# Four more groups of warm-up products, and another order of the steps on all engines

### What is the reference?

```python
def _quantize(w):
    gamma = jnp.mean(jnp.abs(w))
    return jnp.clip(jnp.round(w / (gamma + EPS)), -1.0, 1.0)
...
    x1 = _bitlinear(x, w1)
    x2 = _bitlinear(x, w2)
    hidden = jax.nn.sigmoid(x1) * x2
    return _bitlinear(hidden, w3)
...
proj = hidden_states @ W_in * mup_vector
z, xBC, dt = jnp.split(proj, [D_SSM, D_SSM + CONV_DIM], axis=-1)
conv = conv_b + sum((conv_w[:, k] * xp[:, k:k + L] for k in range(K)))
xBC = jax.nn.silu(conv)
...
def step(state, inp):
    state = state * dA_t[..., None, None] + (dt_t[..., None] * x_t)[..., None] * B_t[:, :, None, None, :]
    y_t = jnp.einsum('bghps,bgs->bghp', state, C_t)
...
g = y * jax.nn.silu(z)
g = g * jax.lax.rsqrt(jnp.mean(jnp.square(g), axis=-1, keepdims=True) + EPS) * norm_w
out = g @ W_out
...
x = x + 0.5 * _L0_ffn_ref(_layernorm(x, axis=-1), L0_ffn_w1, L0_ffn_w2, L0_ffn_w3)
x = x + _L0_attn_ref(_layernorm(x, axis=-1), ...)
x = x + 0.5 * _L0_ffn_ref(_layernorm(x, axis=-1), L0_ffn_w1, L0_ffn_w2, L0_ffn_w3)
```

### Which lines change?

`KEEP` has 17 groups instead of 13, and the four lists of steps are in another order. No step but the four groups is added and none is taken away, no function is changed. The lists are cut here to the stretches with the largest moves.

```diff
-KEEP = (3,) * 13
+KEEP = (3,) * 17
 ...
 "tensor", its beginning
-        keep.0 keep.1 keep.2 keep.3 keep.4 keep.5 keep.6 T.0.0 keep.7 keep.8 wsum.0.0 wsum.0.1 T.0.1 keep.9
-        keep.10 wsum.1.0 wsum.1.1 keep.11 keep.12 gate.0 gate.1 wsum.2.0 wsum.2.1 gate.2 gate.3 up.0.0 up.0.1
+        keep.0 keep.1 keep.2 keep.3 keep.4 keep.5 keep.6 keep.7 keep.8 keep.9 keep.10 T.0.0 keep.11 keep.12
+        keep.13 keep.14 T.0.1 wsum.0.0 wsum.0.1 keep.15 keep.16 wsum.1.0 wsum.1.1 gate.0 gate.1 gate.2 gate.3
+        wsum.2.0 wsum.2.1 up.0.0 up.0.1 gate.4 up.0.2 up.0.3 up.0.4 up.0.5 T.1.0 T.1.1 down.0.0 down.0.1
 ...
 "vector", its beginning
-        fstats.0 faggr.0 feps.0 fstats.1 faggr.1 fshift.0 feps.1 abs.0.0 fshift.1 abs.0.1 xlo.0.0 thr.0 mark.0.0
-        quant.0.0 mark.0.1 xlo.0.1 quant.0.1 quant.0.2 quant.0.3 thr.1 quant.0.4 mark.1.0 quant.0.5 quant.1.0
-        mark.1.1 thr.2 quant.1.1 quant.1.2 stats.F.1 mark.2.0 aggr.F.1 hid.0.0 hid.0.1 quant.2.0 quant.1.3
+        fstats.0 faggr.0 feps.0 fstats.1 fshift.0 faggr.1 feps.1 fshift.1 abs.0.0 abs.0.1 xlo.0.0 thr.0 mark.0.0
+        xlo.0.1 quant.0.0 mark.0.1 quant.0.1 thr.1 quant.0.2 mark.1.0 quant.0.3 quant.0.4 quant.0.5 quant.1.0
+        mark.1.1 quant.1.1 quant.1.2 thr.2 stats.F.1 quant.1.3 aggr.F.1 mark.2.0 quant.1.4 hid.0.0 quant.2.0
 ...
 "scalar", its beginning, and where the diagonal of D (dmat) leaves and arrives
-        warm fapply.0 xhi.0.0 fapply.1 abs.1.0 xhi.0.1 abs.1.1 abs.2.0 abs.2.1 sig.0.0 sig.0.1 sig.0.2 sig.0.3
+        warm fapply.0 fapply.1 xhi.0.0 xhi.0.1 abs.1.0 abs.1.1 abs.2.0 abs.2.1 sig.0.0 sig.0.1 sig.0.2 sig.0.3
 ...
-        hhi.1.3 sig.1.5 hhi.1.4 t.0.0 t.0.1 hhi.1.5 apply.F.3 sig.2.0 sig.2.1 dmat hhi.2.0 xhi.3.0 hhi.2.1
 ...
+        dt.2.0 dmat dts.3.2 dts.3.3 dts.2.2 dts.3.4 c.2.0 c.2.1 dts.3.5 dts.2.3 dts.3.6 dts.2.4 dts.3.7 c.2.2
 ...
 "gpsimd", the first quarter of the block mask (bmask.0)
-        hlo.3.2 hlo.3.3 hlo.3.4 pow.M.2 hlo.3.5 bmask.0 edge.1.0 pow.M.3 dts.1.14 edge.1.1 xnlo.2.0 xnlo.2.1
-        dts.1.17 dts.2.0 dts.2.1 bmask.1 bmask.2 decay.1 edge.2.0 edge.2.1 edge.3.0 bmask.3 dts.2.14 dts.2.17
+        dts.1.1 hlo.3.3 pow.M.2 hlo.3.4 hlo.3.5 dts.1.14 edge.1.0 pow.M.3 edge.1.1 xnlo.2.0 xnlo.2.1 dts.1.17
+        bmask.0 dts.2.0 dts.2.1 bmask.1 bmask.2 edge.2.0 edge.2.1 edge.3.0 bmask.3 dts.2.14 decay.1 dts.2.17
```

More of the change, by code:

```diff
@@ L90 @@
     "tensor": parsed("""
-        keep.0 keep.1 keep.2 keep.3 keep.4 keep.5 keep.6 T.0.0 keep.7 keep.8 wsum.0.0 wsum.0.1 T.0.1 keep.9
-        keep.10 wsum.1.0 wsum.1.1 keep.11 keep.12 gate.0 gate.1 wsum.2.0 wsum.2.1 gate.2 gate.3 up.0.0 up.0.1
-        gate.4 up.0.2 up.0.3 up.0.4 up.0.5 T.1.0 T.1.1 down.0.0 down.0.1 down.0.2 up.1.0 up.1.1 wnorm.0.0
-        down.0.3 down.0.4 down.0.5 up.1.2 up.1.3 T.2.0 T.2.1 down.1.0 down.1.1 up.1.4 up.1.5 down.1.2 t.0.0
-        t.0.1 up.2.0 down.1.3 up.2.1 down.1.4 T.3.0 down.1.5 T.3.1 up.2.2 up.2.3 dt.0.0 c.0.0 c.0.1 up.2.4
@@ L96 @@
[L96 to L105, removed]
@@ L106 @@
-        down.4.3 up.5.2 up.5.3 down.4.4 up.5.4 down.4.5 down.5.0 up.5.5 down.5.1 down.5.2 down.5.3 down.5.4
-        down.5.5
+        keep.0 keep.1 keep.2 keep.3 keep.4 keep.5 keep.6 keep.7 keep.8 keep.9 keep.10 T.0.0 keep.11 keep.12
+        keep.13 keep.14 T.0.1 wsum.0.0 wsum.0.1 keep.15 keep.16 wsum.1.0 wsum.1.1 gate.0 gate.1 gate.2 gate.3
+        wsum.2.0 wsum.2.1 up.0.0 up.0.1 gate.4 up.0.2 up.0.3 up.0.4 up.0.5 T.1.0 T.1.1 down.0.0 down.0.1
+        down.0.2 up.1.0 wnorm.0.0 up.1.1 down.0.3 down.0.4 down.0.5 T.2.0 T.2.1 up.1.2 up.1.3 down.1.0 down.1.1
@@ new lines @@
+        up.1.4 up.1.5 down.1.2 t.0.0 t.0.1 up.2.0 down.1.3 down.1.4 up.2.1 down.1.5 T.3.0 T.3.1 up.2.2 dt.0.0
+        c.0.0 c.0.1 up.2.3 up.2.4 c.0.2 c.0.3 up.2.5 up.3.0 down.2.0 down.2.1 c.0.4 up.3.1 up.3.2 down.2.2
+        down.2.3 t.1.0 t.1.1 down.2.4 down.2.5 up.3.3 seg.0.0 dt.1.0 up.3.4 X.0.0 X.0.1 up.3.5 X.0.2 down.3.0
+        X.0.3 c.1.0 c.1.1 down.3.1 down.3.2 down.3.3 down.3.4 B.0.0 down.3.5 c.1.2 c.1.3 t.2.0 c.1.4 t.2.1
+        ds.0.0 t.3.0 t.3.1 seg.1.0 dt.2.0 dt.3.0 X.1.0 X.1.1 X.1.2 X.1.3 c.2.0 c.2.1 B.1.0 c.2.2 c.2.3 c.2.4
@@ new lines @@
+        c.3.0 c.3.2 c.3.1 ds.1.0 decays.0 decays.1 c.3.3 c.3.4 c.3.5 decays.2 decays.3 decays.4 decays.5
+        decays.6 decays.7 decays.8 decays.9 ct.2.0 decays.10 decays.11 seg.2.0 decays.12 decays.13 z.3.0
+        decays.14 decays.15 z.3.1 X.2.0 X.2.1 X.2.2 X.2.3 B.2.0 z.3.2 xt.0 ds.2.0 decays.16 decays.17 bg.0
+        decays.18 decays.19 skipx.0 tds.0 yst.0 xt.1 yoff.0 z.3.3 bg.1 diag.0 xt.2 yoff.1 yst.1 tds.1 xt.3
+        skipx.1 turn.0 bg.2 diag.1 yoff.2 out.0 tds.2 yst.2 turn.1 bg.3 skipx.2 diag.2 yoff.3 yst.3 out.1
@@ L108 @@
+        skipx.3 turn.2 diag.3 out.2 T.4.0 turn.3 T.4.1 out.3 up.4.0 up.4.1 up.4.2 up.4.3 tt.0 tt.1 up.4.4 up.4.5
+        down.4.0 down.4.1 up.5.0 up.5.1 down.4.2 up.5.2 down.4.3 up.5.3 up.5.4 down.4.4 down.4.5 down.5.0
+        down.5.1 up.5.5 down.5.2 down.5.3 down.5.4 down.5.5
     """),
     "vector": parsed("""
-        fstats.0 faggr.0 feps.0 fstats.1 faggr.1 fshift.0 feps.1 abs.0.0 fshift.1 abs.0.1 xlo.0.0 thr.0 mark.0.0
-        quant.0.0 mark.0.1 xlo.0.1 quant.0.1 quant.0.2 quant.0.3 thr.1 quant.0.4 mark.1.0 quant.0.5 quant.1.0
@@ L132 @@
-        hid.5.2 hid.5.3 hid.5.4 hid.5.5 res.4 res.5
+        fstats.0 faggr.0 feps.0 fstats.1 fshift.0 faggr.1 feps.1 fshift.1 abs.0.0 abs.0.1 xlo.0.0 thr.0 mark.0.0
+        xlo.0.1 quant.0.0 mark.0.1 quant.0.1 thr.1 quant.0.2 mark.1.0 quant.0.3 quant.0.4 quant.0.5 quant.1.0
+        mark.1.1 quant.1.1 quant.1.2 thr.2 stats.F.1 quant.1.3 aggr.F.1 mark.2.0 quant.1.4 hid.0.0 quant.2.0
+        hid.0.1 quant.1.5 hid.0.2 hid.0.3 stats.F.2 aggr.F.2 xlo.1.0 xlo.1.1 hid.0.4 hid.0.5 mark.2.1 quant.2.1
@@ new lines @@
+        winorm stats.F.3 aggr.F.3 hid.1.0 hid.1.1 res.0 stats.M.0 aggr.M.0 hid.1.2 hid.1.3 setup hid.1.4 hid.1.5
+        wilo.0 hid.2.0 wilo.1 res.1 stats.M.1 aggr.M.1 hid.2.1 hid.2.2 conv.0.0.1 conv.0.0.2 conv.0.1.1
+        conv.0.0.3 conv.0.1.2 conv.0.1.3 hid.2.3 hid.2.4 conv.0.2.1 conv.0.2.2 conv.0.2.3 dts.0.8 conv.0.3.1
+        hid.2.5 hid.3.0 dts.0.9 dts.0.10 conv.0.3.2 dts.0.11 dts.0.12 dts.0.13 conv.0.3.3 conv.0.4.1 conv.0.4.2
+        conv.0.4.3 dts.0.15 hid.3.1 dts.0.16 hid.3.2 res.2 stats.M.2 hid.3.3 w.0 xwl.0.0 xwl.0.1 xwl.0.2 hid.3.4
@@ new lines @@
+        xwl.0.3 aggr.M.2 hid.3.5 dts.1.8 dts.1.9 conv.1.0.1 dts.1.10 conv.1.0.2 conv.1.1.1 conv.1.0.3 conv.1.1.2
+        conv.1.1.3 dts.1.11 dts.1.12 dts.1.13 res.3 stats.M.3 dts.1.15 aggr.M.3 dts.1.16 conv.1.3.1 conv.1.2.1
+        conv.1.2.2 conv.1.2.3 conv.1.4.1 conv.1.3.2 conv.1.3.3 conv.1.4.2 conv.1.4.3 xnlo.3.0 xnlo.3.1 state.0
+        w.1 dts.3.0 dts.3.1 xwl.1.0 xwl.1.1 xwl.1.3 xwl.1.2 conv.2.0.1 conv.2.1.1 conv.2.0.2 conv.2.1.2 dts.3.8
+        conv.2.0.3 conv.2.2.1 dts.3.9 conv.2.2.2 conv.2.1.3 dts.3.10 conv.2.2.3 dts.3.11 dts.3.12 dts.3.13
@@ new lines @@
+        dts.3.14 conv.2.4.1 dts.3.15 dts.3.16 conv.2.3.1 dts.3.17 conv.2.3.2 conv.2.4.2 conv.2.3.3 conv.3.0.1
+        conv.2.4.3 conv.3.0.2 conv.3.0.3 dts.2.8 conv.3.2.1 dts.2.9 conv.3.1.1 dts.2.10 stack.1 dts.2.11
+        dts.2.12 conv.3.1.2 dts.2.13 conv.3.2.2 conv.3.1.3 conv.3.2.3 dts.2.15 dts.2.16 conv.3.4.1 conv.3.3.1
+        state.1 conv.3.3.2 conv.3.4.2 conv.3.5.1 conv.3.3.3 conv.3.5.2 conv.3.4.3 conv.3.5.3 w.2 xwl.2.1 xwl.2.0
+        xwl.2.2 xwl.2.3 xdt.0 state.2 g.0 m.0 xdt.1 t2.0 t1.0 g.1 s.0 y.0 xdt.2 gate.0 t2.1 m.1 g.2 t1.1 s.1
@@ L133 @@
+        ms.0 xdt.3 y.1 gate.1 t2.2 m.2 fin.0 g.3 t1.2 s.2 ms.1 y.2 m.3 gate.2 t2.3 t1.3 fin.1 stats.F.4 aggr.F.4
+        ms.2 y.3 gate.3 fin.2 xlo.4.0 stats.F.5 aggr.F.5 ms.3 xlo.4.1 fin.3 stats.F.6 aggr.F.6 hid.4.0 hid.4.1
+        hid.4.2 hid.4.3 xlo.5.0 xlo.5.1 hid.4.4 hid.4.5 hid.5.0 hid.5.1 hid.5.2 hid.5.3 hid.5.4 hid.5.5 res.4
+        res.5
     """),
     "scalar": parsed("""
-        warm fapply.0 xhi.0.0 fapply.1 abs.1.0 xhi.0.1 abs.1.1 abs.2.0 abs.2.1 sig.0.0 sig.0.1 sig.0.2 sig.0.3
@@ L136 @@
-        sig.0.4 hhi.0.0 hhi.0.1 apply.F.1 hhi.0.2 hhi.0.3 xhi.1.0 xhi.1.1 sig.0.5 wisq hhi.0.4 sig.1.0 hhi.0.5
-        apply.F.2 hhi.1.0 sig.1.1 wihi hhi.1.1 expA sig.1.2 sig.1.3 xhi.2.0 hhi.1.2 xhi.2.1 apply.M.0 sig.1.4
-        hhi.1.3 sig.1.5 hhi.1.4 t.0.0 t.0.1 hhi.1.5 apply.F.3 sig.2.0 sig.2.1 dmat hhi.2.0 xhi.3.0 hhi.2.1
-        xhi.3.1 w3last dt.0.0 sig.2.2 sig.2.3 c.0.0 hhi.2.2 c.0.1 dts.0.2 dts.0.3 hhi.2.3 sig.2.4 dts.0.4
-        sig.2.5 dts.0.5 dts.0.6 c.0.2 dts.0.7 hhi.2.4 c.0.3 hhi.2.5 apply.M.1 sig.3.0 sig.3.1 c.0.4 silu.0.0
@@ L141 @@
[L141 to L150, removed]
@@ L151 @@
-        sig.4.2 apply.F.6 sig.4.3 hhi.4.2 xhi.5.0 xhi.5.1 hhi.4.3 sig.4.4 sig.4.5 hhi.4.4 hhi.4.5 sig.5.0
-        sig.5.1 hhi.5.0 sig.5.2 hhi.5.1 hhi.5.2 sig.5.3 sig.5.4 hhi.5.3 hhi.5.4 sig.5.5
+        warm fapply.0 fapply.1 xhi.0.0 xhi.0.1 abs.1.0 abs.1.1 abs.2.0 abs.2.1 sig.0.0 sig.0.1 sig.0.2 sig.0.3
```

(21 more changed lines are left out.)

8 lines of the change are left out of this document (5 added, 3 removed).

### Where does the old version spend its time?

How to read it: one execution, slowest core, us unless ns; L and a number is a source line. 1 busy time by engine, 2 the same in 40 slices (tenths; PEclk the granted TensorE clock), 3 DMA queues, 4 the chain that set the end, 5 groups by cost and what they waited for, 6 DMA issues and landing times.

```text
span 220.9 us, 6121 instructions; the slowest of 8 cores (218.4 to 220.9 us)
## 1 busy us (share of the span) xinstructions
PE 199.7 (90%) x1891; PEld 127.3 (58%) x1891; DVE 161.8 (73%) x343; ACT 171.5 (78%) x375; POOL 141.3 (64%) x199
## 2 busy tenths in 40 slices
...
DMA packets 9583, 7.52 MB, mean 34 GB/s; under 512 B 4816, under 2 KB 8656, under 8 KB 9552
## 3 DMA queue, kind: packets, MB, share of 16 engines
...
...
## 4 chain that ended last, share of the span: by engine, by line
PE 53%; issue 14%; DVE 10%; ACT 9%; POOL 8%; DMA 3%; POOLq 1%; SPq 0%; DVEq 0%; ACTq 0%
PE bank L654 15%; PE bank L688 6%; PE bank L1346 3%; DMA M<-w1T_in 3%; PE bank L1309 3%; PE bank L868 3%; POOL shared L813 3%; PE bank L612 2%; PE bank L859 2%; DVE xc L1140 2%; ACT XB L1364 2%; PE bank L1208 2%; DVE xc_light L1140 2%; POOL rstdF L570 2%; PE bank L914 2%
## 5 line engine op out<-in xcount | busy, mean ns | idle before, releaser
L1140 DVE SCALAR_TENSOR_TENSOR xc_light<-bank,cw,xc_light 128x509 f32<-128x509 f32 x45 | 31.9, 739 | 2.1 <-ACT xc_light L956 1.0
L813 POOL TENSOR_TENSOR shared<-shared 128x512 f16<-128x512 f32 (+1 forms) x24 | 29.0, 1214 | 4.3 <-ACT shared L805 3.7
L654 PE MATMUL bank<-shared,w12T 128*128 128x512 f16 x132 | 30.4, 379 | 0.3 <-DVE shared L796 0.3
L868 PE MATMUL bank<-xnT,wi 128*128 128x512 f16 x126 | 29.0, 379 | 1.4 <-DVE xc_light L1140 1.3
L688 PE MATMUL bank<-w3T,shared 128*128 128x256 f16 x176 | 22.1, 272 | 2.2 <-POOL shared L813 2.0
L1364 ACT ACTIVATE XB<-xdt 32x128 f32<-32x128 f32 x64 | 19.6, 307 | 5.3 <-PE bank L1309 4.6
L1482 POOL TENSOR_TENSOR xu<-xdt,dec 128x512 f32<-128x512 f32 x12 | 17.5, 1488 | 8.3 <-DVE xdt L1399 6.7
L688 PEld LDWEIGHTS bank<-w3T,shared 128*128 128x128 f16 x176 | 16.7, 98 | 7.2 <-issue 4.1
L868 PEld LDWEIGHTS bank<-xnT,wi 128*128 128x128 f16 x126 | 11.8, 97 | 15.4 <-issue 3.5
L654 PEld LDWEIGHTS bank<-shared,w12T 128*128 128x128 f16 x132 | 12.6, 98 | 14.0 <-issue 0.5
L796 DVE SCALAR_TENSOR_TENSOR shared<-shared,bank 128x512 f32<-128x512 f32 (+1 forms) x19 | 12.7, 682 | 10.5 <-ACT shared L785 5.5
...
## 6 DMA issues: line engine op xcount, KB each, us to landing
...
```

The lines of the kernel that those rows point to most:

```text
L654: ins = nc.tensor.matmul(dst[0:n, :], w12T[:, k, col:col + n], xsplit[f][j][:, k, 0:pass_tokens(f)], start=(k == 0 and j == 0), stop=(k == ...
L813: nc.gpsimd.tensor_tensor(low, src, high, ALU.subtract).then_inc(hlo_ready, 1)
L868: ins = nc.tensor.matmul(dst[:], wi16[jw][:, k, col:col + P], xnT[:, jx, k, :], start=(i == 0), stop=(i == len(PRODUCTS) - 1))
L1140: ins = nc.vector.scalar_tensor_tensor(out=dst[:, EDGE:], in0=src[:, EDGE - shift:UNIT - shift], scalar=cw[:, n, tap:tap + 1], in1=dst[:, ...
```

### How fast was the old version?

| | |
|---|---|
| time, median of 3 | 222.59 us (222.39 to 223.07) |
| profiled execution | 222.54 us, span 220.9 us on its slowest core |
| TensorE busy | 199.7 us, 90% |
| ScalarE busy | 171.5 us, 78% |
| VectorE busy | 161.8 us, 73% |
| GpSimd busy | 141.3 us, 64% |
| spans of the 8 cores | 218.4 to 220.9 us |
| chain that ended last | TensorE 53%, issue 14%, VectorE 10%, ScalarE 9%, GpSimd 8% |

### Did it help?

Change in run time: +0.9%.

The changed kernel takes 225.02 us (median of 6 runs, 224.02 to 225.77), the kernel before 222.56 us (6 runs): a ratio of 1.009, with a 95% interval of 1.0052 to 1.0128. It is slower, by 2.5 us in the medians. Some executions fall into a slower state in which the cores of one die have a lower clock, so all medians here are those of the executions outside it.

The account below looks back on a forecast made before the run. Bound by an engine handover at the start, TensorE from 40 to 90 us, the other three engines to 145. Start and mask gains total 1.2 to 2.4 us; two thirds passed on, taken as 1.4, gives 221.2 us (218.4 to 223.6).

Parts of the forecast that it names:

- The rest of the reordering I take as zero on balance: All moved steps other than those at the start and the mask's move: claimed to gain or cost nothing in sum.
- The mask on GpSimd: Middle of the kernel: moving the first mask quarter (3.1 us) off the chain of waits was counted as 0.5 to 1 us.
- The start: Before the next layer norm: quantizing (0.88 us) fills VectorE's 2.58 us idle time before the third threshold, gaining 0.7 to 1.4 us.
- The full stretches pass on perhaps two thirds: Behind the gains: the full stretches were to let two thirds of 1.2 to 2.4 us reach the end, taken as 1.4 us.
- The way to the other side: Strongest case against a gain, start and middle: delays outweigh the filled hole, ending near 223.6 us; slower had 0.22.
- late thresholds: At the start: later first transposes delay the thresholds by 1.2 us, while the filled hole returns only 0.9.
- ScalarE's moved work: In the middle: ScalarE, nearly full, gets the diagonal of D, costing another 0.7 us in the losing case.
- The clock: From 10 to 15 us, half clock before: fewer TensorE holes may allow full rate, making the gain likelier rather than larger.

### Why was the prediction wrong?

Forecast were 221.2 us and a faster kernel; measured were 225.02 against 222.56 us. The step that failed is the sentence "The rest of the reordering I take as zero on balance". A core works through four units of 512 tokens, 0 to 3. The order behind the start cost 4.5 us up to the last state product at about 151 us, 2.1 us between 40 and 59 us and 2.4 us behind that, and ate the lead of 2.0 us that stood at the residual of unit 0 (38.61 us against 40.58, medians of the cores).

**The main cause, the first loss.** VectorE scales the mixer's parameters once, in eleven short instructions at 44 to 51 us. In the kernel before they took 2.4 us and fell into a wait of VectorE. In the changed kernel they fall on GpSimd's large tiles and take 6.2 us on each of the eight cores, and TensorE waits 2.80 us for what follows them. The lead is gone at the residual of unit 1 (+0.1). With this scaling left out and nothing else changed, the kernel took 221.53 us instead of 225.02 and started its last state product 3.2 us earlier; so the scaling costs the changed kernel at most 3.5 us, more than the whole 2.5 us by which it is slower. The prediction did not look at it, since neither the scaling nor the GpSimd steps beside it were moved in their lists. The lead from the start did not bring the two together: with the changed start alone the scaling still took 2.4 us on all cores. The order between 23 and 45 us did: GpSimd's layer norm of unit 0 had begun 0.06 us behind the scaling and began 0.76 us ahead of it. Read from the traces, that comes from TensorE's transposes of unit 2, moved ahead of the up products on which VectorE works just before the scaling; no run isolates that move.

**The second loss, 2.4 us, is not isolated.** It is there with and without the scaling: from the residual of unit 1 to the last state product the kernel before took 92.6 us, with the changed start alone 92.7, the changed kernel 95.0, and 95.0 with the scaling left out. That is why the changed kernel without its scaling (221.53 us) is only level with the kernel before (222.25 in the same series). 1.8 us of it lie ahead of VectorE's third weighting of tokens and 0.6 us between that and the state product. In the first part VectorE is busy 82.0 us instead of 79.8 on core 0: about 0.7 us is one more product of the feed-forward layer inside the stretch, and about 1.3 us are two steps of the dt chain stretched beside GpSimd's instructions (1.37 us instead of 0.42, and 0.77 instead of 0.41). But the first of these took 0.45 us where the scaling was left out, and the stretch was as long, so they do not explain it, and its cause stays open.

**The mask on GpSimd: 0.5 to 1 us of gain did not show.** Building the first quarter of the block mask was to leave the chain of waits at 98 us, and it did; GpSimd idled there (2.44 us on core 0). But it now stands with two other quarters between 110 and 124 us. In the changed kernel 5.8 us of mask are on the chain between 117.6 and 123.9 us, where the chain of the kernel before ran over VectorE, and the step behind it (the edges of unit 2's convolution) begins at 123.96 us on core 0 instead of 121.22. So the work came back on the chain, which makes the mask's move a likely part of the second loss. That is read from the traces; no run puts the mask back.

**Ahead of the last state product.** A transpose of B and a gate projection now stand on TensorE between the third weighting and that product, which takes 4.0 us instead of 3.4. In the kernel before these moves alone cost 2.4 us (224.62 against 222.20). In the changed kernel, taking the gate projection out again gained nothing (225.52 us): there VectorE's weighting, 1.9 us late, was as high a limit. So about 0.6 us of the path is theirs.

**The start: right.** The forecast was a lead of 0.7 to 1.4 us from quantizing ahead of the third threshold. Measured were 1.4 us at the next transposes, and 1.1 us with the start alone; seven other profiled kernels with the same start, one execution each, had 0.3 to 1.5 us. One term in it was off: the first transposes were to come 1.4 us later, since 33 products would need 0.218 us each. They took 6.32 us on the slowest core and 5.53 us on core 0, where TensorE then waited 0.69 us for ScalarE's input, and the transposes came 0.4 us later on the slowest core (8.50 against 8.11) and 0.15 us in the median of the cores.

**"The full stretches pass on perhaps two thirds": right in kind.** With the start alone 1.0 of 1.1 us was still there at the last state product. In the time 0.4 us was left (222.03 against 222.42 us, not clear of noise), since the slowest core counts: it stood 1.6 us above the median of its run, 1.4 in the runs of the kernel before. In the changed kernel the lead never reached those stretches. Two thirds of the forecast's 1.2 to 2.4 us are 0.8 to 1.6, with 1.2 in the middle, not the 1.4 that it took; that slip is small beside the rest.

**The way to the other side.** The prediction gave late thresholds and ScalarE's moved work as the way to lose. The thresholds were not late (the first came at 11.77 us before and 11.79 after, the third at 19.55 and 18.73, medians), so its first term did not occur. What ScalarE's moved work costs by itself no run shows.

**The clock.** The forecast that the gate products may run at the full clock came true for 7 of 8 cores in the profiled execution between 10 and 20 us, where before it was full on 3. But behind the hole of 2.80 us on TensorE, which all eight cores had, three of them were granted less: 0.83 from 50 to 60 us. From the residual of unit 0 to that of unit 1 those three took 20.7 us and the other five 19.6, where every core of the kernel before took 18.1. So 1.5 us of the first loss is there at the full clock, and the clock added 1.1 us on three cores. With the scaling left out, and in the kernel before, it stayed full on all 8 cores from 40 to 60 us. Over 6 executions of the changed kernel the cores whose clock was full throughout (0.999 or more) had a median span of 220.9 us, the others 222.1. The Trainium skill, page "TensorE: Matmul & The Clock Gate", section "What's actually happening", has two levels of this clock, 2.4 and 1.2 GHz, by how busy TensorE has been. The traces agree on the two levels: core 1 was granted 0.50 from 54 to 56 us and 1.00 from 57 to 60 us, and 0.83 is the mean of a stretch of 10 us that was partly at the lower level.
